# The even row of m that two steps share copied in SBUF, the logarithm read from an SBUF copy, and the last rows stored from SyncE's queue

### What does this kernel compute?

```python
aW, dW = _dwt_last(x)                      # db4 wavelet, length 512 -> 259, along w
_, u_LH = _dwt_axis(aW, -2)                # the same along h
u_HL, _ = _dwt_axis(dW, -2)
gm = jnp.sqrt(u_LH ** 2 + u_HL ** 2 + 1e-08)
g = 1.0 / (1.0 + gm ** 2 / _K ** 2)
up = lambda t: jax.image.resize(t, (B, C, H, W), method='linear')     # 259x259 -> 512x512
u_k = x + up(g * u_LH) + up(g * u_HL)      # x: (2, 64, 512, 512)
y = jnp.einsum('bchw,oc->bohw', u_k, conv_w) + conv_b[None, :, None, None]
t = jnp.moveaxis(y, 1, -1)
mu = jnp.mean(t, axis=-1, keepdims=True)
var = jnp.mean((t - mu) ** 2, axis=-1, keepdims=True)
t = (t - mu) / jnp.sqrt(var + _LN_EPS) * ln_w + ln_b                  # over the 64 channels
return jnp.moveaxis(jax.nn.relu(t), -1, 1)
```

### What was edited?

m_rows has three even slots for each batch. From step 1 on the first is no longer loaded: GpSimd copies slot 2 to slot 0 once the first mix of the step before is done, and both the load of the even rows and the first mix wait for that copy. The copies of steps 1 and 2 stand ahead of GpSimd's stores; the copy of step n+3 for batch 0 stands behind the fourth pair of stores of step n (tile 5), that for batch 1 behind the eighth (tile 7). VectorE now writes var from the variance bank as soon as the variances are summed, before the two relus, and ScalarE takes the logarithm from var, later by some instructions. In the last step SyncE's queue stores batch 1's rows.

```diff
...
@@ -407,9 +409,12 @@
                     sp.wait_ge(mixed, GPS * step - GPS + GPS // B * (b + 1))
                 of_batch = m_dram[b * C:(b + 1) * C]
                 for odd in range(2):
-                    n = 2 if odd else 3
-                    src = of_batch[:, bass.ds(RG * step + odd, n, step=2), :]
-                    sp.dma_start(m_rows[odd * C:(odd + 1) * C, b, 0:n], src).then_inc(mr_landed[b], 16)
+                    at = 0 if odd or (isinstance(step, int) and step == 0) else 1
+                    n = 2 if odd else 3 - at
+                    if at:
+                        sp.wait_ge(carried[b], step)
+                    src = of_batch[:, bass.ds(RG * step + 2 * at + odd, n, step=2), :]
+                    sp.dma_start(m_rows[odd * C:(odd + 1) * C, b, at:at + n], src).then_inc(mr_landed[b], 16)
 
             sp.wait_ge(pads_out, 32)
             for u in range(2):
...
@@ -437,10 +442,44 @@
             sp.wait_ge(tail_stored, 16 * TAIL * 2 * NTAIL)
             step(STEPS - 1)
 
+            def store_row(g, r):
+
+                n, u = (STEPS - 1, 0) if r >= 0 else (STEPS - 2, 1)
+                low = tile_row(RG * (STEPS - 1) + r)
+                sp.dma_start(out[B - 1, :, low + g:low + g + 1, :].rearrange("c h w -> c (h w)"),
+                             z[g * C:(g + 1) * C, u, RG * (B - 1) + r % RG, :]).then_inc(z_last[g][r % 2], 16)
+
+            sp.wait_ge(relu_done[B - 1], 16 * RG * (STEPS - 1))
+            for r in range(RG):
+                for g, before in ((1, r - 2), (0, r - 3)):
+                    if before >= g - 1:
+                        sp.wait_ge(z_last[g][before % 2], 16)
+                    else:
+                        sp.wait_ge(z_stored[g][B - 1][before % 2],
+                                   16 * (RG // 2) * (STEPS - 1) + 16 * (before // 2) + 16)
+                store_row(0, r - 1)
+                sp.wait_ge(relu_done[B - 1], 16 * RG * (STEPS - 1) + 16 * (r + 1))
+                store_row(1, r)
+            for g in range(2):
+                for i in range(2):
+                    sp.wait_ge(z_last[g][i], 32)
+
 
         @block.gpsimd
         def _(pool):
+            def carry(step, b):
+
+                pool.wait_ge(mr_landed[b], 32 * step)
+                pool.wait_ge(mixed, GPS * step - GPS + GPS // B * b + 1)
+                pool.sem_inc(carry_seen, 1)
+                nc.gpsimd.tensor_copy(m_rows[0:C, b, 0, :], m_rows[0:C, b, 2, :]).then_inc(carried[b], 1)
+
+            carry(1, 0)
+            carry(1, 1)
+            carry(2, 0)
             for i in range(NTAIL):
+                if i == 1:
+                    carry(2, 1)
                 pool.wait_ge(m_done, 2 * (NIMG + i + 1))
                 for blk in range(2):
                     img = TGROUP * i + 2 * TIMG * blk
...
@@ -472,20 +511,25 @@
                 pool.wait_ge(relu_done[b], 16 * RG * step + 16 * (r + 1))
                 store_row(1, b, step, r, u)
 
-            def step(n, u, last=False):
-                for j in range(TPS):
+            def step(n, u, last=False, carries=True):
+                for j in range(RG if last else TPS):
                     store_z(n, u, j, last)
+                    if carries and j % RG == RG - 1:
+                        carry(n + 3, j // RG)
 
             step(0, 0)
             step(1, 1)
-            with pool.Fori(1, TRIPS) as p:
+            with pool.Fori(1, TRIPS - 1) as p:
                 for u in range(2):
                     step(2 * p + u, u)
-            step(STEPS - 1, 0, last=True)
+            for u in range(2):
+                step(2 * TRIPS - 2 + u, u, carries=False)
+            step(STEPS - 1, 0, last=True, carries=False)
             for b in range(B):
                 for i in range(2):
-                    pool.wait_ge(z_stored[0][b][i], 16 * ((PAIRS - i) // 2))
-                    pool.wait_ge(z_stored[1][b][i], 16 * (PAIRS // 2))
+                    by_sp = RG // 2 if b == B - 1 else 0
+                    pool.wait_ge(z_stored[0][b][i], 16 * ((PAIRS - i) // 2 - by_sp))
+                    pool.wait_ge(z_stored[1][b][i], 16 * (PAIRS // 2 - by_sp))
 
 
         @block.tensor
...
@@ -629,6 +673,8 @@
                 b, r = k // RG, k % RG
                 if r == 0:
                     pe.wait_ge(mr_landed[b], 32 * n + 32)
+                    if not (isinstance(n, int) and n == 0):
+                        pe.wait_ge(carried[b], n)
                 if not (isinstance(n, int) and n == 0 and k < 4):
                     pe.wait_ge(y_copied, TPS * n + k - 3)
                 if not (isinstance(n, int) and n == 0 and k == 0):
...
@@ -853,8 +899,8 @@
 
             def log_var(n):
 
-                act.wait_ge(v_done, GPS * n + GPS)
-                nc.scalar.activation(lvar[:], v_bank, ACT.Ln, bias=ln_eps[:]).then_inc(lvar_done, 1)
+                act.wait_ge(var_done, n + 1)
+                nc.scalar.activation(lvar[:], var[:], ACT.Ln).then_inc(lvar_done, 1)
 
             def exp_var(n):
 
...
@@ -871,8 +917,6 @@
                             square_y(p, t)
                         elif not first:
                             square_y(p - 1, 2 * TPS + t)
-                        if t % TPS == 0 and not (first and t == 0):
-                            log_var(2 * p + t // TPS - 1)
                     if not (last and k == tiles - 2):
                         scale_low(p, k + 2)
                     if first and k == 2:
...
@@ -885,6 +929,7 @@
                         log(NIMG // XB, 1)
                         exp(NIMG // XB, 1)
                     if k % TPS == 2 and not (first and k < TPS):
+                        log_var(2 * p + k // TPS - 1)
                         exp_var(2 * p + k // TPS - 1)
 
             act.wait_ge(ready, WREADY)
...
@@ -1035,9 +1079,10 @@
                                                    ALU.mult, ALU.add).then_inc(q_made, 1)
 
             def read_variance(n, first):
-                dve.wait_ge(lvar_done, n + 1)
+                dve.wait_ge(v_done, GPS * n + GPS)
                 if not first:
                     dve.wait_ge(vr_done, n)
+                    dve.wait_ge(lvar_done, n)
                 nc.vector.tensor_scalar(var[:], v_bank, LN_EPS, None, ALU.add).then_inc(var_done, 1)
 
             def newton(n, part):
...
@@ -1108,12 +1153,10 @@
                         split_r(n, 0, 0)
                     if stats and at == 4:
                         split_r(n, 0, 1)
-                    for j, (back, t) in enumerate(behind):
-                        if j == 1 and stats and at == 0:
-                            read_variance(n, first)
+                    if stats and at == 0:
+                        read_variance(n, first)
+                    for back, t in behind:
                         relu(back, t)
-                    if not behind and stats and at == 0:
-                        read_variance(n, first)
 
             row_weights_of(0, 0)
             add_high(0, 0)

...
```

More of the change, by code:

```diff
@@ L186, in build @@
         gate_one = sb("gate_one", [P, 1])
-        ln_eps = sb("ln_eps", [P, 1])
         zero_row = sb("zero_row", [P, L])
@@ L273, in build @@
         mr_landed = [sem(f"mr_landed{b}") for b in range(B)]
+        z_last = [[sem(f"z_last{g}{i}") for i in range(2)] for g in range(2)]
         z_stored = [[[sem(f"z_stored{g}{b}{i}") for i in range(2)] for b in range(B)] for g in range(2)]
         wr_done = sem("wr_done")
+        carried = [sem(f"carried{b}") for b in range(B)]
+        carry_seen = sem("carry_seen")
         mixed = sem("mixed")
@@ L909, in _ @@
             nc.vector.memset(gate_one[:], GATE_ONE)
-            nc.vector.memset(ln_eps[:], LN_EPS)
             nc.vector.memset(zero_row[:], 0.0).then_inc(cleared, 1)
```

### What did one profiled run look like?

One profiled execution on the slowest core, in us unless ns is written; L12 is line 12 of the kernel. 1 busy time (PEld: TensorE's weight loads), 2 busy tenths in 40 slices (PEclk: granted clock), 3 DMA queues, 4 the chain that ended last, 5 costly groups with the idle time before them and its releaser, 6 DMA issues.

```text
span 1728.3 us, 143083 instructions
## 1 busy us (share of the span) xinstructions
PE 1594.2 (92%) x58896; PEld 1222.7 (71%) x58896; DVE 1453.5 (84%) x3052; ACT 1508.0 (87%) x2613; POOL 565.5 (33%) x1054
## 2 busy tenths in 40 slices
PE   6798999999999987999999999999999999999992
PEld 6798999999999975566666666666666666666661
DVE  1688888888888864799999999999999999999994
ACT  2699999999999967899999999999999999999993
POOL 0000000000000000355555554555555655555555
PEclk8899999999999989999999999999999999999995
DMA  6599999999999974799999999999999999999996
GB/s 201 185 292 282 282 296 281 290 285 280 296 283 290 285 200 122 225 310 306 312 306 314 311 307 294 325 304 314 313 308 292 327 307 310 311 306 317 309 289 145
DMA packets 310480, 488.59 MB, mean 283 GB/s; under 512 B 36521, under 2 KB 242345, under 8 KB 310441
## 3 DMA queue, kind: packets, MB, share of 16 engines
q1 hardware_dynamic: 260232, 351.54, 69.4%
q0 software_dynamic: 50208, 136.52, 21.8%
HBM read 317.25 MB, written 170.66 MB: 282 GB/s over the span
## 4 chain that ended last, share of the span: by engine, by line
PE 77%; DMA 12%; issue 5%; SPq 3%; ACT 2%; DVE 0%; POOL 0%; POOLq 0%; DVEq 0%; ACTq 0%
PE banks L657 15%; PE banks L670 13%; PE banks L511 12%; DMA y<-in_x_dram 12%; PE banks L640 10%; PE banks L702 9%; PE banks L685 8%; PE banks L522 8%; SPq L334 1%; SPq L366 1%; SPq L350 1%; ACT y L851 0%; ACT y_sq L847 0%; PE banks L614 0%; PE banks L597 0%
## 5 line engine op out<-in xcount | busy, mean ns | idle before, releaser
L461 POOL DMA_DIRECT2D out_dram<-z x1038 | 559.2, 540 | 460.9 <-DVE z L1025 161.5
L511 PE MATMUL banks<-bands,y 64*64 64x70 f32 x16384 | 479.4, 224 | 52.7 <-DMA y<-in_x_dram 31.9
L511 PEld LDWEIGHTS banks<-bands,y 64*64 64x64 f32 x16384 | 455.0, 135 | 66.2 <-issue 65.2
L522 PE MATMUL banks<-sums,x_rows 64*64 64x70 f32 x16384 | 491.7, 224 | 9.7 <-issue 9.1
L522 PEld LDWEIGHTS banks<-sums,x_rows 64*64 64x64 f32 x16384 | 462.3, 134 | 13.2 <-issue 9.9
L851 ACT ACTIVATE y<-banks,b_scaled,lnw_col 128x512 f32<-128x512 f32 x520 | 415.0, 798 | 0.0
L1082 DVE TENSOR_TENSOR z<-banks,y 128x512 f32<-128x512 f32 x520 | 334.5, 685 | 79.5 <-PE banks L702 26.6
L847 ACT ACTIVATE y_sq<-banks,b_cent 128x512 f32<-128x512 f32 x520 | 365.8, 703 | 6.1 <-PE banks L670 5.7
L640 PEld LDWEIGHTS banks<-w_cent,m_rows 64*64 64x64 f32 x10400 | 222.6, 135 | 165.4 <-issue 158.1
L841 ACT ACTIVATE q_sb<-banks,row_w 128x320 f32<-128x320 f32 x520 | 250.0, 541 | 87.4 <-PE banks L640 83.9
L657 PE MATMUL banks<-x_rows,w_cent 64*64 64x512 f32 x2080 | 296.3, 616 | 10.8 <-issue 4.6
(11 more groups left out here) (40 smaller groups left out, 1273.1 us busy)
## 6 DMA issues: line engine op xcount, KB each, us to landing
x_rows<-in_x_dram SPq DMA_DIRECT2D x520, 256.0 KB, 5.4
out_dram<-z POOLq DMA_DIRECT2D x1038, 128.0 KB
y<-in_x_dram SPq DMA_DIRECT2D x256, 512.0 KB, 5.5
m_scratch<-m_out SPq DMA_DIRECT2D x128, 259.0 KB, 5.1
m_rows<-m_scratch SPq DMA_DIRECT2D x130, 194.2 KB, 4.5
m_rows<-m_scratch SPq DMA_DIRECT2D x130, 129.5 KB, 4.8
y<-in_x_dram SPq DMA_DIRECT2D x8, 192.0 KB
sums<-in_bands_dram SPq DMA_DIRECT2D x1, 536.0 KB, 9.8
```

The costliest lines, as they stand in the source:

```text
L461: pool.dma_start(out[b, :, bass.ds(low + g, 1), :].rearrange("c h w -> c (h w)"), z[g * C:(g + 1) * C, u if r >= 0 else 1 - u, t, :]).then ...
L511: last = nc.tensor.matmul(h_bank(q)[HB * c:HB * c + HB, :, HB * k + at:HB * k + at + n], x_in[rows, s, k, P * q + HB * c:P * q + HB * c + HB],
L522: last = nc.tensor.matmul(w_bank(v)[HB * c:HB * c + HB, :, HB * (k // 2) + at:HB * (k // 2) + at + QW], hfilt[rows, s % 2, q, 1 - f, P * b ...
```

### How fast was the old version?

| what | value |
|---|---|
| median of 3 runs | 1732.44 us (1725.59 to 1732.89) |
| the profiled execution: time / span | 1729.95 / 1728.3 us |
| busy, whole span: TensorE, VectorE, ScalarE, GpSimd | 1594.2, 1453.5, 1508.0, 565.5 us |
| busy, 1100 to 1670 us: the same | 554.27, 518.66, 522.48, 314.08 us |
| VectorE's copy of 128x512 into SBUF (line 919), mean | 686 ns |
| waits in 1100 to 1600 us: stores on VectorE's relu; stores on earlier stores | 71.9 us in 31; 61.1 us in 52 |

### What was expected?

TensorE set the second stage's pace; with the late copy, the step becomes 14.7 + 8.6 = 23.3 us, 7.6 more, over 62 steps 470 us, about 2200. A possible lower clock lifted this to 2220 us, range 2080 to 2400.

### Did it help?

New time over old: 1.3672, so slower.

The kernel after takes 2362.65 us (median, 2352.39 to 2371.87) against 1731.39 us before (median of four runs): a ratio of 1.3672, 95% interval 1.3601 to 1.3742. The first stage is as before (TensorE busy 583.64 of the first 640 us against 577.57). The time is lost in the second stage, in nearly all of its steps.

A forecast was written before the change was run, and what follows sets the result against it.

The forecast's parts named there:

- The chain: Second stage, each step: relu, five stores 3.3 us, copy 0.6, load 4.5; mix 8.5 to 9 us after relu, not 1.
- The gain: Second stage: 2 to 3% less traffic, variance bank free earlier, last stores a few us sooner; faster by over 0.5%: 0.06.
- The lower clock: Second stage: TensorE, idle a third of the time, may lose clock, lengthening its 10 us of the loop; a little more.

### Why was the prediction right, and which term was too small?

**The cause.** The kernel became 631 us slower because of where the copy of the shared row stands in GpSimd's program. It stands behind stores that wait for a relu, and in the kernel before that relu ended only 1 us before TensorE's mix, the matmuls that read the copied row. With the same copies put one step earlier in the program the kernel took 1748.83 us instead of 2362.65; without the copies, the rest of the change kept, 1724.65 us. Moved forward by two pairs of stores, the copies cost 197 us less.

**The chain, right in place and size.** The forecast was a loop in each step: relu, five stores, copy, load, mix, and from that mix to the next relu. It put five stores at 3.3 us, the copy at 0.6 and the load at 4.5, so a mix some 8.5 to 9 us after the relu. The trace shows 3.27 us from the released store to the copy and 5.15 us (median of 19 steps) from copy to mix. The copy was shorter than estimated, 0.42 us, and the load with its way to TensorE a little longer, 4.7 us. In the trace the copy, whose data had landed a step before, began at 1516.22 us, only when the last of the five stores had been issued. The Trainium skill, "TensorE: Matmul & The Clock Gate", section "Architectural detail: the array is 16× 32×32, not 1× 128×128", says that GpSimd's queue is strictly first in, first out for each of its cores; the trace agrees, as the copy kept its place behind the stores.

**The gain, rightly left out.** The forecast gave the lighter load, the earlier read of the variance and the last stores next to nothing. Alone, the latter two gain 0.4%; all of the change, with the copies one step earlier, is 1% slower than the kernel before.

**The lower clock, too small.** The forecast was a loop of 23.3 us, 470 us in all, and about 20 us for a lower clock, 2220 us. The mean step is 25.9 us, 2.6 us more than the loop, which over 62 steps is 160 us instead of 20. They lie between the late mix and the relu of the next step: from mix to TensorE's next convolution of x the median is 4.95 us instead of 3.0, and in 9 of 21 steps the part from there to the stores that the relu releases takes 13.7 us instead of 11.9. Two things overlap there, and each is enough to keep the convolution late.

- The clock. After 7.5 us without work TensorE starts at 1.2 GHz (granted 0.50 from 1521.2 to 1524.2 us in the trace after, 1.00 from 1534.4 to 1537.5), and the first 40 matmuls of the mix take 1.35 us instead of 0.81. The Trainium skill, "TensorE: Matmul & The Clock Gate", section "HAM oscillation — how this bites in real kernels", tells of this case, a wait for data in every turn of a loop after which each turn starts at the low clock; the trace agrees, with 0.50 at the start of that turn and a mean of 0.80 in the stage. In the kernel after this is what holds the convolution: TensorE is busy for 4.36 of the 4.40 us from 1521.2 us on, and idles only 2.8 us in front of the convolutions of 22 steps.
- The x rows. They stand behind the m rows in SyncE's queue, so a load that waits for the copy holds them up too. The forecast missed this wait. The lower clock mostly hides it; it shows once TensorE is fast.

With extra matmuls in the stall the mean clock rose to 0.94 and the kernel still took 2348.73 us, as TensorE then waited for x rows, 22.2 us in 22 steps; even in the 12 of 21 steps at full clock from the mix on the convolution came only after 3.7 to 5.0 us. With the x rows also issued first it took 2257.69 us. In 12 of 22 steps of that run the clock was full from the mix on, the convolution came after 3.0 us and the step took mostly some 23.2 us; in the other 10 the clock was low (0.50 to 0.65) and the convolution came after 4.4 to 5.0 us, although TensorE hardly waited in front of it (3.1 us in 23 steps). The x rows first without work in the stall was not tried, so the 105 us are not divided between the two; by the 2.8 us of idle time it would have gained little (estimate: 0.1 us a step).

### What carries over to other kernels?

Before moving work to an idle engine, ask what stands ahead of it in that engine's program and when that is released; an engine that is busy a third of the time can still run an instruction a whole step too late. Data that was there a step earlier went through a chain of relu, store, copy, load and mix, and the same instruction one step earlier in the program costs 1% instead of 37%. And a load that comes to wait on a new semaphore can hold up the loads behind it in its queue: here, with the clock raised, issuing the x rows ahead of it gained 91 us.

### What did the runs show of the hardware?

Long runs of small matmuls came with pauses. With 240 extra matmuls of 102 columns a step ahead of the late mix, TensorE issued 128 weight loads and 128 matmuls at a time and then paused, for 0.71 to 2.36 us, with nothing that the profile shows it to wait for; the first convolution of x in each step had 4.9 us of such idle time in front of it (222 us in 45 steps), where the kernel before idles 3.8 us in front of all of them in 36 steps. Twenty matmuls of 512 columns in the same place ran through in 4.52 us. That the pauses are the fetch of instructions wasn't tested. The Trainium skill, "Runtime: NRT & Kernel Launch", section "Instruction fetch mechanics", gives blocks of 256 instructions for the refill, which would fit 128 and 128, and says that crossing a block is mostly hidden; if these pauses are the fetch, here it was not.

A stall can hide a second one. With the extra matmuls of 512 columns TensorE's other work took 1.6 us a step less (busy for 464.65 of 570 us, 99.5 of them with the extra matmuls, in 22.25 steps: 16.4 us, against 18.0 after the change), and the kernel gained 14 us, no more than the spread of its runs.
